# Attention-value products in blocks of four units, with six probability buffers

### Which function is being tuned?

```python
ada = jax.nn.silu(c) @ W_ada + b_ada
shift_msa, scale_msa, gate_msa, shift_mlp, scale_mlp, gate_mlp = jnp.split(ada, 6, axis=-1)
h = _modulate(_layernorm(x), shift_msa, scale_msa)
x = x + gate_msa * _attention(h, W_qkv, b_qkv, W_proj, b_proj)
h = _modulate(_layernorm(x), shift_mlp, scale_mlp)
mlp = jax.nn.gelu(h @ W_fc1 + b_fc1, approximate=True) @ W_fc2 + b_fc2
x = x + gate_mlp * mlp

# _attention
scores = jnp.einsum('blhd,bmhd->bhlm', q * scale, k)
attn = jax.nn.softmax(scores, axis=-1)
o = jnp.einsum('bhlm,bmhd->blhd', attn, v).reshape(b, l, c)
```

### What was edited?

Slots and blocks are counted over the 32 units of a batch instead of within a group. The first four units keep blocks of two; the other 28 units form seven blocks of four, so that there are 9 blocks in a batch where there were 16. A block stands in TensorE's program in the unit two behind its last one (units 3, 5, 9, 13, ..., 29; the last block behind unit 31, after the transposes of `norm_chunks`). The exponentials go round six slots: the four of Pr, and two more in PrX, which lies on the bytes of oH and oL (the two parts of the gelu output, used in the MLP stage alone). The semaphore `av` counts blocks. The number and the form of all instructions that compute stay the same.

```diff
@@ -87,7 +87,9 @@
         hAH, hAL, hAR = sb("hAH", [P, KC, L], f32r), sb("hAL", [P, KC, L], f32r), sb("hAR", [P, L], f32r)
         hMH, hML, hMR = sb("hMH", [P, KC, L], f32r), sb("hML", [P, KC, L], f32r), sb("hMR", [P, L], f32r)
 
+        o_at = nc.sbuf_base
         oH, oL = sb("oH", [P, NG, HL], f32r), sb("oL", [P, NG, HL], f32r)
+        PrX = nc.alloc_sbuf_tensor_at("PrX", [P, 2, 2, L], f32, offset=o_at)
         o_hi, o_lo, o_rest = sb("o_hi", [P, KC, HL], f32r), sb("o_lo", [P, KC, HL], f32r), sb("o_rest", [P, HL], f32r)
         oN = sb("oN", [P, HT, 3 * P], f32)
         oS = sb("oS", [P, L], f32)
@@ -195,6 +197,16 @@
 
         def row_slots(k):
             return SLOT_OF.get(k, (0, 1, 2))
+
+        SLOT = [Pr[:, i, :, :] for i in range(4)] + [PrX[:, i, :, :] for i in range(2)]
+        BLOCKS = [range(0, 2), range(2, 4)] + [range(i, i + TT) for i in range(TT, NG * U, TT)]
+        NB = len(BLOCKS)
+
+        def block_of(i):
+            return next(k for k, r in enumerate(BLOCKS) if i in r)
+
+        def blocks_at(i):
+            return [k for k, r in enumerate(BLOCKS) if r[-1] + 2 == i]
 
         def first_batch(b):
             return isinstance(b, int) and b == 0
@@ -481,21 +493,22 @@
                               QS[0:MROW + 3, g * G + j, half_of(p // 2)], start=True, stop=True)
             i.then_inc(p2, 1)
 
-        def values(b, p, k):
-            pe = nc.tensor
+        def values(b, k):
+            pe, units = nc.tensor, BLOCKS[k]
+            p = units[0] // U
             if k == 0:
-                if p == 0:
-                    pe.wait_ge(mxd, N1 * (NG * b + 2) + EARLY + 3)
-                    pe.wait_ge(vf, TT * (b + 1))
-                else:
-                    pe.wait_ge(osd, NG * b + p)
-            pe.wait_ge(ex, U * (NG * b + p) + 2 * k + 2)
-            for u in (2 * k, 2 * k + 1):
+                pe.wait_ge(mxd, N1 * (NG * b + 2) + EARLY + 3)
+                pe.wait_ge(vf, TT * (b + 1))
+            elif units[0] % U == 0:
+                pe.wait_ge(osd, NG * b + p)
+            pe.wait_ge(ex, U * NG * b + units[-1] + 1)
+            for i in units:
+                u = i % U
                 g, kb = p % 2 * 2 + u // TT, u % TT
                 for j in range(G):
-                    i = pe.matmul(Cb[32 * j:32 * j + 32, half_of(u // TT)], V[:, kb, g * G + j, :],
-                                  Pr[:, u % 4, j // 2, half_of(j % 2)], start=(kb == 0), stop=(kb == TT - 1))
-            i.then_inc(av, 1)
+                    m = pe.matmul(Cb[32 * j:32 * j + 32, half_of(u // TT)], V[:, kb, g * G + j, :],
+                                  SLOT[i % len(SLOT)][:, j // 2, half_of(j % 2)], start=(kb == 0), stop=(kb == TT - 1))
+            m.then_inc(av, 1)
 
         def to_tokens(b, p):
 
@@ -609,20 +622,22 @@
                     if (p, u) == (2, 2):
                         pe.wait_ge(om, NG * b + 1)
                         max_rows(b, 3)
-                    if u == 1 and p > 0:
-                        values(b, p - 1, TT - 1)
+                    if u < 3:
+                        for k in blocks_at(p * U + u):
+                            values(b, k)
                     if u == 4 and p > 0:
                         to_tokens(b, p - 1)
                     if (p, u) == (2, 6):
                         to_channels(b, 0, more)
                     if (p, u) == (3, 1):
                         project(b, 0)
-                    if u in (3, 5, 7):
-                        values(b, p, (u - 3) // 2)
+                    if u >= 3:
+                        for k in blocks_at(p * U + u):
+                            values(b, k)
             if more:
                 qk_tile(b + 1, QKT - 1)
             norm_chunks(b, 0)
-            values(b, NG - 1, TT - 1)
+            values(b, NB - 1)
             if more:
                 v_front(b + 1, 0)
             to_tokens(b, NG - 1)
@@ -803,21 +818,20 @@
                 if isinstance(b, int) and b == 0:
                     act.wait_ge(v_wq, 6)
                 else:
-                    act.wait_ge(av, TT * NG * b)
+                    act.wait_ge(av, NB * b)
             act.activation(V[:, t, :, 0:D], v_bank(b, t)[:, 0:C].rearrange("p (h d) -> p h d", h=H), ACT.Copy).then_inc(vf, 1)
 
         def exps(b, g, u):
             act = nc.scalar
             act.wait_ge(p2, U * (NG * b + g) + u + 1)
-            if u >= 4:
-                act.wait_ge(av, TT * (NG * b + g) + u // 2 - 1)
-            elif g > 0:
-                act.wait_ge(av, TT * (NG * b + g) + u // 2 - 1)
-            act.activation(Pr[:, u % 4, :, :], BB[u % 2][:, :, :], ACT.Exp, scale=SCALE).then_inc(ex, 1)
+            i = U * g + u
+            if i >= len(SLOT):
+                act.wait_ge(av, NB * b + block_of(i - len(SLOT)) + 1)
+            act.activation(SLOT[i % len(SLOT)], BB[u % 2][:, :, :], ACT.Exp, scale=SCALE).then_inc(ex, 1)
 
         def take(b, g):
             act = nc.scalar
-            act.wait_ge(av, TT * (NG * b + g + 1))
+            act.wait_ge(av, NB * b + block_of(U * (g + 1) - 1) + 1)
             if g > 0 or not (isinstance(b, int) and b == 0):
                 act.wait_ge(den, NG * b + g)
             act.activation(oS[:, :], Cb[:, :], ACT.Copy).then_inc(osd, 1)
```

### Where does the old version spend its time?

The page is one execution under the profiler, slowest core; times in us unless marked ns, Lnnn a source line. Parts: engine busy times, 40 slices in busy tenths (PEclk is TensorE's granted clock), DMA queues, the critical chain, the costliest instruction groups (busy, mean ns, idle before and its releaser), DMA issues. The chain is left out here.

```text
span 469.6 us, 8981 instructions
## 1 busy us (share of the span) xinstructions
PE 424.8 (90%) x3365; PEld 304.4 (65%) x3365; DVE 333.4 (71%) x655; ACT 258.5 (55%) x426; POOL 134.8 (29%) x163
## 2 busy tenths in 40 slices
PE   1885368999999999999999999999999999997996
PEld 0354013456689885556699884566799865565996
DVE  3896677876768897876578988855688877553621
ACT  1122013777664436786745357786744367875554
POOL 1455010243221443330411623332303523100152
PEclk9898655999999999999999999999999999997999
DMA  8985643000256401201467001102553012000000
GB/s 240 257 246 164 140 113 101 3 3 16 78 166 150 102 28 26 79 2 34 120 161 169 25 27 53 51 2 67 160 135 96 23 30 78 3 3 1 1 25 27
DMA packets 35904, 37.66 MB, mean 80 GB/s; under 512 B 4602, under 2 KB 34001, under 8 KB 35861
## 3 DMA queue, kind: packets, MB, share of 16 engines
q1 hardware_dynamic: 35861, 37.08, 29.0%
HBM read 27.37 MB, written 9.45 MB: 78 GB/s over the span
## 5 line engine op out<-in xcount | busy, mean ns | idle before, releaser
L816 ACT ACTIVATE Pr<-B 128x1024 f32<-128x1024 f32 x128 | 128.2, 1021 | 55.7 <-PE B L480 54.7
L1032 DVE TENSOR_REDUCE mx<-A 128x1 f32<-128x512 f32 x212 | 137.1, 686 | 23.9 <-PE A L450 23.6
L450 PE MATMUL A<-KS,QS 108*128 108x512 bf16 x212 | 82.4, 392 | 4.2 <-DVE mx L1039 1.5
L480 PE MATMUL B<-QS,KS 111*128 111x256 bf16 x512 | 78.4, 278 | 0.5 <-ACT Pr L816 0.4
L496 PE MATMUL Cb<-Pr,V 128*32 128x256 f32 x1024 | 68.5, 385 | 0.0
L480 PEld LDWEIGHTS B<-QS,KS 111*128 111x128 bf16 x512 | 47.1, 99 | 27.9 <-issue 11.6
L703 PE MATMUL B<-W2H,oH 128*128 128x288 f32 x144 | 53.7, 373 | 0.2 <-POOL oL L1367 0.2
L496 PEld LDWEIGHTS Cb<-Pr,V 128*32 128x32 f32 x1024 | 26.7, 109 | 25.4 <-issue 9.5
L1322 POOL TENSOR_TENSOR qk<-FQ,qk 126x512 bf16<-126x512 f32 (+1 forms) x20 | 25.9, 1295 | 60.1 <-DVE qk L1025 56.8
L703 PE MATMUL B<-W2L,oH 128*128 128x288 f32 x144 | 42.5, 295 | 0.0
L703 PE MATMUL B<-W2H,oL 128*128 128x288 f32 x144 | 42.5, 295 | 0.0
(11 more groups left out here) (208 smaller groups left out, 890.4 us busy)
## 6 DMA issues: line engine op xcount, KB each, us to landing
QS<-qk_scratch SPq DMA_DIRECT2D x96, 72.0 KB
KS<-qk_scratch SPq DMA_DIRECT2D x96, 72.0 KB
qk_scratch<-qk SPq DMA_DIRECT2D x16, 378.0 KB
xs<-in_x SPq DMA_DIRECT2D x4, 576.0 KB, 6.6
x<-in_x SPq DMA_DIRECT2D x4, 576.0 KB, 3.9
out<-x SPq DMA_DIRECT2D x8, 288.0 KB, 2.2
QS<-mr SPq DMA_DIRECT2D x96, 2.0 KB
Pr<-in_w_ada SPq DMA_DIRECT2D x6, 216.0 KB, 5.1
```

Source lines behind the costliest of these rows:

```text
L450: pe.matmul((A[n % 2] if bank is None else bank)[:, :], QS[0:QROWS, h, qb * P:(qb + 1) * P], KS[0:QROWS, h, :], start=True, stop=True).the ...
L480: i = pe.matmul(BB[u % 2][:, j // 2, half_of(j % 2)], KS[0:MROW + 3, g * G + j, kb * P:(kb + 1) * P], QS[0:MROW + 3, g * G + j, half_of(p ...
L816: act.activation(Pr[:, u % 4, :, :], BB[u % 2][:, :, :], ACT.Exp, scale=SCALE).then_inc(ex, 1)
L1032: dve.tensor_reduce(mx[:, g % 2, column(n):column(n) + 1], (A[n % 2] if bank is None else bank)[:, :], AX, ALU.max, negate=True).then_inc( ...
```

### How long did it take before?

| | |
|---|---|
| median of 3 runs | 471.32 us (469.48 to 471.36) |
| profiled execution, its own time | 471.4 us |
| span of its profile | 469.6 us |
| granted TensorE clock, mean | 0.953 |
| TensorE busy | 424.8 us (90%) |
| VectorE busy | 333.4 us (71%) |
| ScalarE busy | 258.5 us (55%) |
| GpSimd busy | 134.8 us (29%) |

### What did the forecast say?

The attention was taken as bound by TensorE from 212 to 236 us, ScalarE from 204 to 212, TensorE with VectorE over the row maxima from 180 to 204. 3.8 + 0.8 - 1.4 = 3.2 us gained: 468.1 us, range 464.3 to 472.4.

### Faster or slower?

The kernel now needs 1.4% more time.

The changed kernel takes 477.2 us (median of 4 runs, 475.13 to 477.75) against 470.4 us for the kernel before (4 runs): ratio 1.0135, 95% interval 1.0104 to 1.0166. It is slower by about 6.4 us (4.9 to 7.8), where 468.1 us had been forecast, and it lies above the upper end of the forecast, 472.4 us.

The account below looks back on a forecast made before the run.

Parts of the forecast that it names:

- A switch between value products and other work costs 0.24 us: Attention, each change between 32-column value products and full-width work: estimated 0.24 us lost, at most 28 x 0.24 = 6.7 us.
- Four such switches behind unit 17 count in every batch, 3.8 us: Attention behind unit 17, where TensorE is the limit: four switches saved a batch, 4 x 4 x 0.24 = 3.8 us gained.
- Among the row maxima VectorE starves once for longer instead of twice, 0.2 us gained a batch: Attention's row maxima: one longer VectorE wait behind a block of four replaces two; 0.2 us gained a batch, 0.8 in all.
- ScalarE runs dry, 0.35 us a batch: ScalarE's full stretch of the attention: it runs dry behind a long block, about 0.35 us lost a batch, 1.4 in all.
- The last block, now of four units and ahead of the MLP, costs nothing: End of the attention: the moved last block costs nothing, since ScalarE is busy with the MLP's front at that time.
- The way to the other side: Seven long blocks a batch starve VectorE and ScalarE 0.5 us more each; 475 us at half size; chance of slower 0.14.

### Why was the prediction wrong?

The forecast was a gain of 3.2 us; the kernel lost 6.4 us by the ratio. The main cause is that nine long and short value blocks in place of 16 pairs take away what TensorE had to do while VectorE and ScalarE worked: ahead of its score products and its products for the row maxima TensorE stood idle for 13.7 us, before for 4.7 us. Forecast and measurement are 9.6 us apart. Two steps of the forecast failed, the first by 6.3 us and the second by 3.7 us; the rest came out 0.4 us better than forecast:

- Among the row maxima (up to the value block in unit 17 of the 32) a gain of 0.8 us was forecast; the blocks there end 5.55 us later over the four batches, 5.17 us of it in the first three.
- From there to the last block of the last batch, which has no next batch, 0.6 us was forecast as gained (four switches less ScalarE's 0.35 us); 3.1 us were lost, all of it idle time of TensorE.

In the same stretch of the other three batches 1.8 us was forecast as gained, and 2.8 - 0.6 = 2.2 us were gained (0.6 us lost between units 17 and 21, 2.8 us gained behind them). Together 5.55 + 3.1 + 0.6 - 2.8 = 6.4 us up to the last blocks.

*A switch between value products and other work costs 0.24 us: right.* The forecast gave it as an estimate, without its working. Behind unit 21 of the first three batches, where TensorE has the next batch's products between the scores, three switches a batch are saved. With blocks of four only there the stretch was 0.78 us shorter, 0.26 us for each switch, and the whole kernel took 467.6 us, ratio 0.9938 (0.9915 to 0.9962). In the changed kernel the same stretch is 0.92, 0.95 and 0.95 us shorter; about 0.2 us of that isn't the switches', since VectorE's normalized output is ready earlier there (its transposes begin 0.60 us after the scores ahead of them in place of 0.79 us). The trace shows the edges as weight loads idle for 0.21 us ahead of a block and 0.41 us behind it. The Trainium skill, page "TensorEngine Tiling (Array Packing)", section "Tiling Modes", says that changing the tiling mode (not just the tile) drains TensorE; the trace agrees in kind, and the page gives no time for it.

*Four such switches behind unit 17 count in every batch, 3.8 us: wrong in one batch of four.* This step of the prediction took its limit from the second batch, where TensorE was busy in all of 24 us, and carried it to all. The last batch has no next one; between its blocks stand mostly scores, and there ScalarE's exponentials (1.02 us each) and the two score banks set the pace. A long block and the next scores take 1.86 + 0.6 us, and the banks hold at most two exponentials of work, part of it already spent when the block begins. ScalarE stood idle for 1.3 us behind two of the blocks where it had been 0.48 us, and TensorE then waited up to 1 us for a free bank, 3.1 us in all in place of 0.16 us. With fours there alone and pairs elsewhere, the last batch's last block ended 3.08 us later, its MLP began 2.35 us later, and the kernel took 472.58 us, ratio 1.0036 (1.0018 to 1.0054). With half exponentials there, the cost of fours up to the block of unit 29 fell from 2.34 to 0.57 us: ScalarE's time is most of it, not all.

*Among the row maxima VectorE starves once for longer instead of twice, 0.2 us gained a batch: wrong in sign, and the largest error.* VectorE's waits did become fewer and longer (in the second batch four in place of six, up to 1.6 us in place of 0.7 us), but they didn't become less (3.9 us in place of 3.2 us), and the lost times were 2.55, 1.31, 1.31 and 0.38 us by batch up to unit 17. The count looked only at the maxima. The last batch, which has no other VectorE work of the next batch there, shows what that alone is: 0.38 us, a small loss. The rest goes with side work (statistics in the first batch, normalizing for the next batch in the first three) that had run around the blocks of units 7, 11 and 15. These blocks are gone, and the work fell into stretches in which TensorE waits for maxima. With most of that work moved under the long blocks that are left, the first three batches won back 1.07 us each, and the kernel took 472.36 us, ratio 1.0038 (1.0020 to 1.0056) in place of 1.0135. In the second and third batch that leaves 0.24 us. In the first it leaves 1.5 us: mean and variance for the next batch weren't moved, and TensorE waits 0.90 us for a maximum behind them where it is 0.21 us in the second batch; and one normalizing instruction took 1.4 us in place of 0.42 us, for a reason that wasn't tested.

*ScalarE runs dry, 0.35 us a batch: right in size for three batches only.* Units 17 to 21 took 0.2 us longer there though a switch of 0.24 us is saved, so the cost is about 0.44 us. The last batch is told above.

*The last block, now of four units and ahead of the MLP, costs nothing: nearly so.* In the first three batches the MLP's first product comes 5.43 to 5.44 us after its end, before 5.38 us. In the last batch its end is 3.45 us later than before, but the MLP begins only 2.72 us later: TensorE's wait for ScalarE's copy behind the block fell from 2.16 to 1.43 us.

*The way to the other side*, long blocks that starve VectorE and ScalarE by 0.5 us more each, 7.3 us slower at full size and 475 us at half size, was what happened in kind, with a chance of 0.14 for slower. It spoke of the engines' hunger alone; the side work that lost its cover and the batch without a successor stood neither in it nor in the sum.

*The six buffers* cost nothing that can be measured: with them and pairs everywhere the kernel took 471.53 us, ratio 0.9994 (0.9971 to 1.0018), and the blocks ended where they did before.

### What carries over to other kernels?

Merging short pieces of TensorE work saves an edge for each (0.24 us here), and it also removes a slot under which other engines worked; here it paid only where TensorE had independent products between the pieces, and there the merge alone gave 0.6%. Ahead of such a change, list for each engine what runs under the pieces that will vanish, side work too, and look at the batch that has no successor by itself. More buffers behind an engine (six for the exponentials) didn't keep it fed here, where the buffers ahead of it (two score banks, at most 2 x 1.02 us of exponentials) held less work than the longest piece with the next scores (2.5 us). Whether a third score bank would mend it, and what the gain of 0.6% and the moved side work give together, wasn't run.

### What did the runs show of the hardware?

The timing of such a chain is very even. In the stretches at the full granted clock the ends of the same blocks, in programs that differ only elsewhere, agree within 0.01 to 0.03 us over 50 us. The scatter of the launch times (469.0 to 471.36 us for the kernel before) therefore isn't likely to lie there, though each kernel has only one trace.

One place where identical work takes different times is the end of the last attention, from the end of the last value block to the MLP's first product. In three kernels that have pairs in that batch it took 4.59 us at a granted clock of 1.00, 5.15 us at 0.81 (the kernel before) and 5.61 us at 0.68. TensorE stands idle there for 2.16 us, waiting for ScalarE's copy, and then for 1.14 us more. In the kernel before, four transposes took 0.66 us behind the first wait, and the next four 1.12 us behind the second, at a granted clock of 0.50, so 1.2 GHz:

```profile
427.92 0.66 PE L511 MATMUL B<-ident,oS 128*128 128x128 f32 x4 [2.16 <-ACT oS L823]
...
429.72 1.12 PE L541 MATMUL B<-ident,oN 128*128 128x128 f32 x4 [1.14 <-DVE oN L1056]
```

In the kernel at 1.00 both took 0.66 us, and in the one at 0.68 both took 1.12 us, behind the same waits. A difference of 1 us at such a place, in one trace each, says nothing about a change.
